# A session-graph recommender kernel: in each unit of the graph sum, TensorE adds up the unit before it ahead of multiplying its own one-hots with the table

## The chip, the cores and the metric

The kernel runs on one core of a Trainium2 chip. The metric is the device time in microseconds of one execution, from its start to its end; it is compared as a median of several executions. The profile is taken on one execution of the same program.

## What is computed

The reference does two rounds of a sparse product over a graph of 12,500 items and 200,000 edges, then scores 1024 sessions:

```python
def spmm(h):
    return segment_sum(adj_val[:, None] * h[adj_col], adj_row, num_segments=12500)
h = E; acc = E                      # E: 12500 x 128, float32
for _ in range(2):
    h = l2norm(spmm(h)); acc = acc + h
graph_item_embs = acc / 3
...
scores = 12.0 * l2norm(sess_emb) @ l2norm(graph_item_embs).T   # 1024 x 12500
```

`sess_emb` comes from an attention over the 50 items of a session (tanh, sigmoid, a few 128-wide products). The change touches only the sparse product.

## The kernel before

The edges are sorted by row. Two rounds ("layers" 0 and 1) each walk over all edges in 17 **periods** of 11,520 edges, behind a short head. A period holds 6 direct groups and 3 parts.

A **direct group** has 1024 edges. GpSimd fetches their table rows by 8 indirect DMAs (line 648), VectorE makes 8 selection matrices (L1402), and TensorE multiplies them (`sum_group`, L738, 8 products). ScalarE's copy of the indices for the set after next (L1048) waits for the group's sum. There are three sets of buffers. One more indirect DMA per period fetches the edges that did not fit (the "spill").

A **part** has 1792 edges whose rows TensorE takes out of a copy of the table in SBUF (`gnat_b`), with no DMA. A part is cut into 7 **units** of 4, 4, 3, 4, 3, 4, 3 chunks, 21 units a period. A unit `u` passes through these steps:

- `spread_columns(u)` on TensorE (L748) spreads the column numbers of the unit into the bank `pm`; ScalarE's `distances` (L1063) and `one_hots` (L1082) turn them into one-hots `oh`.
- `block_rows(u)` on TensorE (L759) multiplies those one-hots with the table, four products of 32 columns a chunk, into the one bank `py[0]` (`brow_ps`). It waits for `oh_ready` and for `brow_ready` of unit u-1, that is, for the bank to be read out.
- `copy_rows(u)` on ScalarE reads that bank into `brows`: in layer 0 as one multiplication a chunk (L1075), in layer 1 as one copy (L1071).
- `block_sums(u)` on TensorE (L771, and L775 for the spill) multiplies `brows` with VectorE's `bsel` (L1433 in layer 0, L1429 in layer 1) and adds up a part in one bank. It waits for `copy_rows(u)` and `bsel`.

The order on each engine is the order of the code; the engines meet only at semaphores. TensorE's `unit(u)` issues the spread of u+1 first. `copy_rows` of unit 0 has a wait of its own: since 21 is odd, units 20 and 0 share a buffer of `brows`, so it waits for `block_sums(20)` of the period before (`bsummed`, t+1). The direct groups stand in front of units 0, 3, 7, 10, 14 and 17 (`units_of`).

In layer 0 the engines also sort the parts of the next period between the units: TensorE at unit 4 (`order`, L795), at units 11 to 15 (`ninths`, L802, which VectorE feeds by L1510 and L1512), at 16 (L808, L812) and at 17 (L815). VectorE's heavy part of it (`pairs` to `slots`) lies at units 4 to 10. Quads of finished rows are worked off at some units once ready (L856 and L868 on TensorE at units 3 and 12, and in layer 1 at 8 and 17 too).

Of the kernel before, what the change touches and what calls it, by code (L numbers as in the profile page):

```python
# [19 lines left out]
def session_graph_scores(nc, items, inputs, alias, adj_row, adj_col, adj_val, E, pos_emb,  # L20
# [93 lines left out]
    with ExitStack() as ctx:  # L114
# [263 lines left out]
        def unit_at(layer, u):  # L378

            return layer * PERIODS * UNITS + u  # L380

        def chunks(u):

            first, end = (-(-CH * x // PU) for x in (u % PU, u % PU + 1))
            return range(u // PU * CH + first, u // PU * CH + end)

        def with_spill(u):

            return u % PU == PU - 1

        def selects_done(layer, u):

            return layer * PERIODS * SELECTS + u // PU * (CH + 1) - (-CH * (u % PU) // PU)
# [43 lines left out]
        def part_bank_free(layer, i, k, first):  # L437

            return add_place(layer, i, (0, DIRECT_ADD[1], DIRECT_ADD[3])[k], first) + 1
# [288 lines left out]
        def _(pe):  # L728
# [13 lines left out]
            def spread_columns(layer, i, u):  # L742
                t = i * UNITS + unit_at(layer, u)
                if layer == 0 and u == 0:
                    pe.wait_ge(sorted_groups, i + 1)
                pe.wait_ge(dist_done, t + 1)
                for c, b in enumerate(chunks(u)):
                    last = mm(bcol_ps[:, c * P:(c + 1) * P], pick16[:, b:b + 1].broadcast_to([P, P]),  # L748
                              bcol[:, bass.ds(i * P, P)], start=True, stop=True)
                last.then_inc(bcol_spread, 1)  # L750

            def block_rows(layer, i, u):
                t = i * UNITS + unit_at(layer, u)
                pe.wait_ge(oh_ready, t + 2)
                pe.wait_ge(brow_ready, t + 1)
                for c, b in enumerate(chunks(u)):
                    for j in range(LANES):
                        at = slice(j * TILE, (j + 1) * TILE)
                        last = mm(brow_ps[at, c * D:(c + 1) * D], oh[:, u % 2, c * P + j * TILE:c * P + (j + 1) * TILE],  # L759
                                  gnat_b[:, min(b % CH * LANES + j, BLK - 1), :], start=True, stop=True,  # L760
                                  tile_position=(0, j * TILE))
                last.then_inc(brow_gathered, 1)

            def block_sums(layer, i, u, first):
                t = i * UNITS + unit_at(layer, u)
                pe.wait_ge(brow_ready, t + 2)
                if u % PU == 0:
                    pe.wait_ge(acc_done, part_bank_free(layer, i, u // PU, first))
                pe.wait_ge(bsel_ready, i * SELECTS + selects_done(layer, u + 1))
                for c, b in enumerate(chunks(u)):  # L770
                    last = mm(banks[PART_BANK[u // PU]], brows[:, u % 2, c * D:(c + 1) * D], bsel[:, u % 2, c, :],  # L771
                              start=b % CH == 0, stop=False)
                if with_spill(u):
                    pe.wait_ge(spill_landed, 16 * (layer * PERIODS + i + 1))
                    last = mm(banks[PART_BANK[u // PU]], spill[:, (layer * PERIODS + i) % 2, :], bsel[:, u % 2, CU - 1, :],  # L775
                              start=False, stop=True)
                last.then_inc(bsummed, 1)

            def unit(layer, i, u, first, final):
                if u + 1 < UNITS:  # L780
                    spread_columns(layer, i, u + 1)
                elif not final:
                    spread_columns(layer, i + 1, 0)
                block_rows(layer, i, u)
                if u:
                    block_sums(layer, i, u - 1, first)
                elif not first:
                    block_sums(layer, i - 1, UNITS - 1, False)

            def sort_sums(n, m, when):  # L790
                if when["order"] == m:
                    pe.wait_ge(sort_step, sort_at(n, S_HOT))
                    hot = block_hot.rearrange("p (a r) b -> p r a b", r=BQ)
                    for r in range(BQ):
                        last = mm(order_ps, before, hot[:, r, :, :], start=r == 0, stop=r == BQ - 1)  # L795
                    last.then_inc(order_done, 1)
                for e in when["ninths"].get(m, ()):
                    pe.wait_ge(sort_step, sort_at(n, S_RANK + 2 * (e + 1)))
                    for c in range(PIECE):
                        a, r = divmod(e * PIECE + c, BQ)  # L800
                        half = r % 2 * HALF
                        last = mm(halves_ps[half:half + HALF, a, :], recs[:, e % 2, c, :], slot_hot[:, e % 2, c, :],  # L802
                                  start=r < 2, stop=r >= BQ - 2, tile_position=(0, half))
                    last.then_inc(ninth_done, 1)
                if when["fold"] == m:
                    pe.wait_ge(halves_copied, n + 1)
                    for a in range(PART):
                        last = mm(slots_ps[:, a, :, :], folded[:, a, :], fold[:, 0:2 * CH], start=True, stop=True)  # L808
                    last.then_inc(slots_done, 1)
                if when["bad"] == m:  # L810
                    pe.wait_ge(sort_step, sort_at(n, S_RANK))
                    mm(bad_ps, every, bad16, start=True, stop=True).then_inc(bad_done, 1)  # L812
                if when["decode"] == m:
                    pe.wait_ge(sort_step, sort_at(n, S_PLACE))
                    tr(place_ps, place_f, ident[:, :]).then_inc(place_done, 1)  # L815
# [86 lines left out]
            def period(layer, i, first=False, final=False):  # L902
                if not first:
                    if layer == 0:
                        pe.wait_ge(sorted_groups, i + 1)
                    ready = ready_quads(pe, i)
                for m in range(DIRECT):
                    sum_group(layer, DIRECT_BANK[m], (ALONE + m) % SETS, direct_use(layer, i, m),
                              bank_free(layer, i, m, first))
                    for u in units_of(m):  # L910
                        unit(layer, i, u, first, final)
                        if layer == 0 and not final:
                            sort_sums(i + 1, u, SORT)
                        if not first:
                            quad_steps(ready, layer, i, u)
# [945 lines left out]
```

## Time and profile before

| | us |
|---|---|
| median of 3 executions (2885.12 to 2896.91) | 2893.51 |
| the profiled execution's own time | 2896.21 |
| its span, first to last instruction | 2894.4 |
| TensorE busy in the span | 2505.5 (87%) |
| VectorE busy | 2017.8 (70%) |
| GpSimd busy | 1969.4 (68%) |
| ScalarE busy | 1766.0 (61%) |

The profiled execution stands 2.7 us above the median. Layer 0 fills the span up to about 1385 us, layer 1 up to about 2515 us, and the sessions the rest. Busy time of TensorE counts its products; a line "L759 ... x32" is a run of 32 product instructions (each float32 product is two).

### The profile page before, as it was taken

To read this page: it belongs to the slowest core of one execution; us is meant where nothing else is said; L and a number is where in the kernel's file an instruction comes from. 1 tells how busy PE (TensorE), PEld (TensorE's weight loads), DVE (VectorE), ACT (ScalarE), POOL (GpSimd) and SP (SyncE) were. 2 spreads that over 40 slices of the span, in tenths; PEclk is the share of its full clock that TensorE was granted. 3 is DMA by queue.
4 is the path that set the end of the run, shared out by engine and by line. 5 is a ranking of instruction groups with operands and counts; after the bars stand their busy time and mean duration, and the time that the engine had idled before them with its cause. 6 is when DMAs were issued, how large, how long until landed. Compare 5 with 4: busy or idle time off the path is not lost.

```text
span 2894.4 us, 93784 instructions
## 1 busy us (share of the span) xinstructions
PE 2505.5 (87%) x34877; PEld 2051.6 (71%) x34878; DVE 2017.8 (70%) x6234; ACT 1766.0 (61%) x4447; POOL 1969.4 (68%) x1940
## 2 busy tenths in 40 slices
PE   3888889988888988889599999999999999757888
PEld 2777777777777777778378888888888888624444
DVE  6787887777777778775357877777776666525554
ACT  1566667666666666667156766666766666534554
POOL 6777766666666666665477777777777777467740
PEclk9999999999999999999699999999999999857999
DMA  7412211111111111111522222222222222211434
GB/s 144 64 50 51 53 47 49 46 48 47 45 51 48 47 51 48 51 46 47 136 54 62 76 62 69 62 69 61 71 66 61 69 69 61 52 50 52 139 122 178
DMA packets 177953, 193.51 MB, mean 67 GB/s; under 512 B 97374, under 2 KB 136248, under 8 KB 177496
## 3 DMA queue, kind: packets, MB, share of 16 engines
q0 software_dynamic: 61824, 126.67, 17.3%
q1 hardware_dynamic: 115672, 60.75, 7.6%
q8 instruction: 286, 4.69, 0.7%
q14 instruction: 171, 1.40, 0.2%
HBM read 148.77 MB, written 38.51 MB: 65 GB/s over the span
## 4 chain that ended last, share of the span: by engine, by line
PE 36%; POOL 30%; issue 15%; DVE 11%; ACT 6%; DVEq 1%; SPq 1%; DMA 1%; POOLq 0%; ACTq 0%
POOL arena L648 29%; PE py L759 8%; PE win L738 5%; PE win L771 5%; PE pt L802 4%; PE py L771 3%; ACT stages L1075 2%; DVE arena L1402 2%; PE py L958 2%; PE pt L949 2%; PE pm L748 2%; DVE stages L1433 2%; DVE temps L1476 2%; DVE temps L1510 1%; DVE small L1512 1%
## 5 line engine op out<-in xcount | busy, mean ns | idle before, releaser
L648 POOL DMA_INDIRECT arena<-in_L_rec_E,idx_ring x849 | 923.8, 1088 | 410.7 <-issue 237.1
L648 POOL DMA_INDIRECT arena<-h_scratch,idx_ring x849 | 814.4, 959 | 301.3 <-issue 258.4
L759 PE MATMUL py<-gnat,arena 128*32 128x128 f32 x20400 | 718.5, 279 | 73.6 <-ACT stages L1075 49.6
L1063 ACT ACTIVATE arena<-pm,stages 128x512 f16<-128x512 f32 (+1 forms) x714 | 459.5, 644 | 309.7 <-PE pm L748 299.0
L759 PEld LDWEIGHTS py<-gnat,arena 128*32 128x32 f32 x20400 | 529.4, 111 | 158.9 <-issue 91.4
L1429 DVE TENSOR_SCALAR stages<-arena,stages 128x128 f32<-128x128 f32 x1275 | 364.3, 365 | 234.1 <-PE win L771 115.1
L771 PE MATMUL win<-stages 128*128 128x128 f32 x3400 | 508.1, 290 | 20.3 <-DVE stages L1433 9.7
L771 PEld LDWEIGHTS win<-stages 128*128 128x128 f32 x3400 | 418.0, 192 | 117.3 <-issue 95.2
L1082 ACT ACTIVATE arena<-arena,stages 128x512 f32<-128x512 f16 (+1 forms) x714 | 483.6, 677 | 22.3
L1402 DVE TENSOR_SCALAR arena<-arena 128x128 f32<-128x128 f32 x1712 | 462.7, 362 | 40.7 <-PE win L738 31.6
L738 PE MATMUL win<-arena 128*128 128x128 f32 x2852 | 392.5, 287 | 67.5 <-DMA arena<-h_scratch,idx_ring 47.8
L738 PEld LDWEIGHTS win<-arena 128*128 128x128 f32 x2852 | 353.0, 197 | 92.6 <-DMA arena<-h_scratch,idx_ring 55.2
L1075 ACT ACTIVATE stages<-py,stages 128x128 f32<-128x128 f32 x1275 | 363.6, 362 | 33.0 <-PE py L759 21.3
L1048 ACT COPY idx_ring<-arena 128x8 int32<-128x8 int32 (+1 forms) x214 | 41.9, 197 | 502.0 <-PE win L738 406.3
L1433 DVE TENSOR_TENSOR stages<-arena,stages 128x512 f32<-128x512 f32 (+1 forms) x357 | 223.1, 632 | 160.3 <-PE py L771 82.3
L748 PE MATMUL pm<-bcol,stages 128*128 128x128 f16 x2550 | 263.3, 222 | 0.6 <-DVEq L1543 0.6
L771 PE MATMUL py<-stages 128*128 128x128 f32 x1700 | 253.2, 290 | 0.1
L771 PEld LDWEIGHTS py<-stages 128*128 128x128 f32 x1700 | 208.0, 191 | 47.4 <-issue 47.3
L748 PEld LDWEIGHTS pm<-bcol,stages 128*128 128x128 f16 x2550 | 200.5, 99 | 22.6 <-issue 14.0
L802 PE MATMUL pt<-temps,small 128*64 128x128 f32 x1428 | 145.6, 314 | 79.4 <-DVE small L1512 78.7
L1510 DVE TENSOR_TENSOR temps<-arena,eslot 128x384 f32<-128x384 f32 x238 | 132.3, 556 | 103.0 <-PE pt L802 99.7
L1071 ACT COPY stages<-py 128x512 f32<-128x512 f32 (+1 forms) x357 | 186.6, 523 | 16.9 <-PE py L775 9.3
(241 smaller groups left out, 2643.7 us busy)
## 6 DMA issues: line engine op xcount, KB each, us to landing
scores<-stages SPq DMA_DIRECT2D x24, 768.0 KB, 3.4
arena<-in_L_rec_E,idx_ring POOLq DMA_INDIRECT x849, 2.5
arena<-h_scratch,idx_ring POOLq DMA_INDIRECT x849, 2.6
h_scratch<-temps SPq DMA_DIRECT2D x24, 256.0 KB
small<-in_L_rec_E SPq DMA_DIRECT2D x24, 256.0 KB
g_scratch<-temps SPq DMA_DIRECT2D x24, 256.0 KB
scores<-arena SPq DMA_DIRECT2D x8, 768.0 KB, 5.1
arena<-g_scratch,cidx POOLq DMA_INDIRECT x100, 2.5
```

Source lines behind the costliest of these rows:

```text
L648: nc.gpsimd.indirect_dma_start(dst, None, src, bass.IndirectOffsetOnAxis(ap=index, axis=0)).then_inc(s, 16)
L738: last = mm(banks[bank], gath[0:parts, s, :], sel[0:parts, s, :], start=k == 0, stop=k == columns - 1)
L748: last = mm(bcol_ps[:, c * P:(c + 1) * P], pick16[:, b:b + 1].broadcast_to([P, P]), bcol[:, bass.ds(i * P, P)], start=True, stop=True)
L759: last = mm(brow_ps[at, c * D:(c + 1) * D], oh[:, u % 2, c * P + j * TILE:c * P + (j + 1) * TILE], gnat_b[:, min(b % CH * LANES + j, BLK - ...
L771: last = mm(banks[PART_BANK[u // PU]], brows[:, u % 2, c * D:(c + 1) * D], bsel[:, u % 2, c, :], start=b % CH == 0, stop=False)
L802: last = mm(halves_ps[half:half + HALF, a, :], recs[:, e % 2, c, :], slot_hot[:, e % 2, c, :], start=r < 2, stop=r >= BQ - 2, tile_positio ...
L1063: nc.scalar.activation(dist[:, 0:n], bcol_ps[:, 0:n], ACT.Abs, bias=minus_lane).then_inc(dist_done, 1)
L1075: last = nc.scalar.mul(brows[:, u % 2, at], brow_ps[:, at], bval[:, bass.ds(i * CHUNKS + b, 1)])
L1082: nc.scalar.activation(oh[:, u % 2, 0:n], dist[:, 0:n], ACT.Relu, bias=plus_one[:, 0:1], scale=-1.0).then_inc(oh_ready, 1)
L1402: v.tensor_scalar(sel[:, j * Q + k, :], iota[:, 0:W], rowrel[:, bass.ds(c + k, 1)], val[:, bass.ds(c + k, 1)], ALU.is_equal, ALU.mult).the ...
L1429: v.tensor_scalar(bsel[:, u % 2, c, :], iota, brow[:, at], bval[:, at], ALU.is_equal, ALU.mult).then_inc(bsel_ready, 1)
L1433: v.tensor_tensor(bsel[:, u % 2, 0:n, :], iota.unsqueeze(1).broadcast_to([P, n, W]), brow[:, bass.ds(i * CHUNKS + b, n)].unsqueeze(2).broa ...
```

## The change

`block_sums(u-1)` now comes ahead of `block_rows(u)` in TensorE's `unit`. Nothing else differs: no instruction is added or removed, and the lists of ScalarE, VectorE, GpSimd and SyncE are the same.

```diff
                 elif not final:
                     spread_columns(layer, i + 1, 0)
-                block_rows(layer, i, u)
                 if u:
                     block_sums(layer, i, u - 1, first)
                 elif not first:
                     block_sums(layer, i - 1, UNITS - 1, False)
+                block_rows(layer, i, u)
```

First place: TensorE in layer 0, units 17 to 20 of the first period, behind the direct group of unit 17 (L738). L815 is a step of the sort. Before:

```order
L738 MATMUL win<-arena 128x128 x8
L748 MATMUL pm<-bcol,stages 128x128 x3
L759 MATMUL py<-gnat,arena 32x128 x16
L771 MATMUL py<-stages 128x128 x3
L815 MATMUL pt<-ident,arena 128x128
L748 MATMUL pm<-bcol,stages 128x128 x4
L759 MATMUL py<-gnat,arena 32x128 x12
L771 MATMUL py<-stages 128x128 x4
L748 MATMUL pm<-bcol,stages 128x128 x3
L759 MATMUL py<-gnat,arena 32x128 x16
```

The same place in the changed kernel:

```order
L738 MATMUL win<-arena 128x128 x8
L748 MATMUL pm<-bcol,stages 128x128 x3
L771 MATMUL py<-stages 128x128 x3
L759 MATMUL py<-gnat,arena 32x128 x16
L815 MATMUL pt<-ident,arena 128x128
L748 MATMUL pm<-bcol,stages 128x128 x4
L771 MATMUL py<-stages 128x128 x4
L759 MATMUL py<-gnat,arena 32x128 x12
L748 MATMUL pm<-bcol,stages 128x128 x3
L771 MATMUL py<-stages 128x128 x3
```

Between a unit's L759 and the L771 that uses its copied result stood another unit's L771 and a spread (L748); now only the spread stands there, where neither a group nor a step of the sort comes between.

Second place: TensorE at the seam between two periods, units 0 to 2 of the second period. L775 closes the last part of the period before. Before:

```order
L738 MATMUL win<-arena 128x128 x8
L748 MATMUL pm<-bcol,stages 128x128 x4
L759 MATMUL py<-gnat,arena 32x128 x16
L771 MATMUL py<-stages 128x128 x3
L775 MATMUL py<-stages 128x128
L748 MATMUL pm<-bcol,stages 128x128 x3
L759 MATMUL py<-gnat,arena 32x128 x16
L771 MATMUL win<-stages 128x128 x4
```

The same place in the changed kernel:

```order
L738 MATMUL win<-arena 128x128 x8
L748 MATMUL pm<-bcol,stages 128x128 x4
L771 MATMUL py<-stages 128x128 x3
L775 MATMUL py<-stages 128x128
L759 MATMUL py<-gnat,arena 32x128 x16
L748 MATMUL pm<-bcol,stages 128x128 x3
L771 MATMUL win<-stages 128x128 x4
L759 MATMUL py<-gnat,arena 32x128 x16
```

Here the sum of unit 20 (L771, L775) moved ahead of the first product of the new period (L759).

Third place: ScalarE at the same seam, in both kernels alike. L1056 is the copy for the spill, L1063 the distances, L1082 the one-hots, L1075 the copy of the rows:

```order
L1048 COPY idx_ring<-arena 128x8
L1056 COPY stages<-stages 128x1
L1063 ACTIVATE arena<-pm,stages 128x512
L1082 ACTIVATE arena<-arena,stages 128x512
L1075 ACTIVATE stages<-py,stages 128x128 x4
L1063 ACTIVATE arena<-pm,stages 128x384
L1082 ACTIVATE arena<-arena,stages 128x384
```

ScalarE copies the rows of a unit (L1075) behind the one-hots of the next, as before.

## Rows read from the trace of the kernel before

**Rows 1.** The page, first part: engine, busy us (share of span), instructions.
```profile
PE 2505.5 (87%) x34877; PEld 2051.6 (71%) x34878; DVE 2017.8 (70%) x6234; ACT 1766.0 (61%) x4447; POOL 1969.4 (68%) x1940
```

**Rows 2.** Stretches of layer 0 and layer 1: busy us (instructions), clock share, DMA.
```profile
700.00:1350.00 650.00, 581.19 (x8748) 493.01 (x8738) 501.02 (x1355) 430.86 (x1178) 445.13 (x415) 0.97 0.19 49
...
1900.00:2400.00 500.00, 471.00 (x7536) 409.10 (x7537) 361.91 (x1264) 337.85 (x790) 380.25 (x394) 1.00 0.26 67
```

**Rows 3.** What TensorE waited for, layer 0, 700 to 1350: us, times, longest.
```profile
PE pt L802 <- DVE small L1512: 32.1, 41, 1.8
PE py L759 <- ACT stages L1075: 25.6, 52, 1.3
```

**Rows 4.** What TensorE waited for, layer 1, 1900 to 2400.
```profile
PE py L759 <- ACT stages L1071: 10.9, 16, 0.7
PE win L738 <- DMA arena<-h_scratch,idx_ring: 9.4, 18, 1.1
PE py L738 <- DMA arena<-h_scratch,idx_ring: 7.0, 11, 0.8
```

**Rows 5.** What GpSimd waited for in the same stretch of layer 1.
```profile
POOL arena L648 <- issue: 117.6, 386, 0.3
```

**Rows 6.** Timeline in layer 1, consecutive units without a group between: start, us, engine.
```profile
1808.45 0.33 PE L748 MATMUL pm<-bcol,stages 128*128 128x128 f16 x3
...
1808.71 1.08 PE L759 MATMUL py<-gnat,arena 128*32 128x128 f32 x32
...
1809.72 1.16 PE L771 MATMUL py<-stages 128*128 128x128 f32 x8
1809.95 0.56 ACT L1071 COPY stages<-py 128x512 f32<-128x512 f32 x1
...
1810.71 0.39 PE L748 MATMUL pm<-bcol,stages 128*128 128x128 f16 x4
...
1811.03 0.86 PE L759 MATMUL py<-gnat,arena 128*32 128x128 f32 x24
...
1811.82 1.16 PE L771 MATMUL py<-stages 128*128 128x128 f32 x8
...
1812.49 0.46 ACT L1071 COPY stages<-py 128x384 f32<-128x384 f32 x1
```

**Rows 7.** Timeline in layer 1 at unit 3, where a quad stands.
```profile
2025.39 0.60 PE L856 MATMUL pt<-ident,temps 128*128 128x128 f32 x4
2025.83 0.39 PE L748 MATMUL pm<-bcol,stages 128*128 128x128 f16 x4
```

**Rows 8.** Timeline in layer 0, unit 19 to unit 1 over a period's seam.
```profile
777.01 0.86 PE L759 MATMUL py<-gnat,arena 128*32 128x128 f32 x24 [0.26 <-ACT stages L1075]
...
777.93 0.88 ACT L1075 ACTIVATE stages<-py,stages 128x128 f32<-128x128 f32 x3 [0.45 <-PE py L759]
...
783.17 1.14 ACT L1075 ACTIVATE stages<-py,stages 128x128 f32<-128x128 f32 x4 [0.72 <-PE py L775]
...
784.46 1.08 PE L759 MATMUL py<-gnat,arena 128*32 128x128 f32 x32 [1.22 <-ACT stages L1075]
...
785.60 1.14 ACT L1075 ACTIVATE stages<-py,stages 128x128 f32<-128x128 f32 x4 [0.16 <-PE py L759]
```

**Rows 9.** Timeline of TensorE in layer 0, units 11 and 12.
```profile
739.70 1.13 PE L771 MATMUL win<-stages 128*128 128x128 f32 x8 [1.25 <-DVE stages L1433]
742.67 1.81 PE L802 MATMUL pt<-temps,small 128*64 128x128 f32 x12 [1.84 <-DVE small L1512]
...
746.14 1.94 PE L759 MATMUL py<-gnat,arena 128*32 128x128 f32 x32
748.01 1.07 PE L771 MATMUL win<-stages 128*128 128x128 f32 x6
```

**Rows 10.** TensorE alone, behind those waits and at the seam: busy, granted clock, DMA.
```profile
784.00:788.00 4.00, 3.51 (x70) 1.00 0.28 49
...
744.00:748.20 4.20, 4.02 (x46) 0.50 0.17 47
```

## Prediction

> **What bounds the kernel now.** I first read the busy shares of the page: TensorE is busy 87% of the span, far ahead of the others [rows 1]. An average says little, so next came the stretches of each layer. In layer 0 TensorE is busy 581 of 650 us, in layer 1 471 of 500, GpSimd 380 of 500 [rows 2]. Then the waits of each engine there. In layer 1 GpSimd waits for nothing but its own issue gaps: 386 gaps make 117.6 us, and 380.25 + 117.6 fills the 500 us [rows 2, 5]. So layer 1 goes at GpSimd's pace: 394 gathers in 500 us, 49 to a period, make 8.04 periods of 62.2 us. TensorE is close behind. It waits 9.4 + 7.0 us for gathers in that stretch [rows 4], 2.0 us a period; its own work with its waits on ScalarE takes 60.2 us. Layer 0 has no such pacer: 415 gathers are 8.5 periods of 76.7 us, and GpSimd is busy for only 445 of 650 us [rows 2]. There TensorE waits for the other two engines: 32.1 us for VectorE's feed of the ninths, 25.6 us for ScalarE's copy of the rows, 3.0 us a period [rows 3].
>
> The timelines give the unit's cycle. In layer 1 (unit with four chunks) the product L759 starts at 1808.71, the sum L771 1.01 us later, the next spread 0.99 after that, the next L759 0.32 after that [rows 6]. TensorE never stops: 2.3 us a unit. ScalarE's copy of that unit starts at 1809.95, ends at 1810.51, and the next L759 could have gone 0.5 us earlier. The copy hides behind the *other* unit's sum.
>
> **The change part by part.** No work is added. What moves is the cover of the copy. TensorE needs `copy_rows(u)` at the same place as before, right behind the spread of u+2: it was L759 of u+1 that waited for the bank, now it is L771 of u that waits for the data. But the product that starts the copy now comes one sum later, so between product and need lies only the spread.
>
> From the start of a product of four chunks to the start of its copy, when ScalarE is free, it takes 1.14 us (784.46 to 785.60), with three chunks 0.92 (777.01 to 777.93) [rows 8]. The copy takes 1.14 or 0.88 in layer 0 [rows 8], 0.56 or 0.46 in layer 1 [rows 6]. From its end to TensorE's start I take 0.15 (783.17 + 1.14 = 784.31 to 784.46) [rows 8]. TensorE spends meanwhile 1.01 us (or 0.79, from 1811.03 to 1811.82) on the product and about 0.29 on the spread [rows 6]. The stall in an uncovered unit:
>
> - layer 1, four chunks: 1.14 + 0.56 + 0.15 - 1.01 - 0.29 = 0.55; three chunks: 0.92 + 0.46 + 0.15 - 0.79 - 0.29 = 0.45.
> - layer 0: 1.14 + 1.14 + 0.15 - 1.30 = 1.13; three chunks: 0.92 + 0.88 + 0.15 - 1.08 = 0.87.
>
> ScalarE is free in time: distances and one-hots of the next unit follow the last copy and take about 1.3 us, while sum and product take 2.0. Units 2, 6, 9, 13, 16 and 20 have a direct group behind the product, about 1.8 us of cover, so they cost nothing. Unit 0 costs nothing new: its copy waited for the sum of unit 20, and TensorE already stood 1.22 us [rows 8]; the earlier sum ends that wait, the short cover makes a stall of 1.13: -0.1. That leaves 14 units a period, 11 with four chunks and 3 with three.
>
> **Layer 1.** 11 x 0.55 + 3 x 0.45 = 7.4 us a period. Off this: 0.1 for unit 0; about three quads, each 0.44 of cover [rows 7], 1.2; and the 10.9 us in 8.04 periods that TensorE already waits for the same copy [rows 4], 1.4, which the new stalls swallow. Net 4.7. Only what exceeds the 2.0 us of waiting for gathers shows: 60.2 + 4.7 = 64.9 against 62.2, +2.7 a period, 16 paced periods, **+43 us**. Ends: 0 if GpSimd's pace holds, 4.7 x 17 = 80 if its cover is useless.
>
> **Layer 0**, fifteen full periods. I walked through one, 711 to 789 us. (a) Units 0 to 3: 1.0 us lost at unit 1, 0.7 at unit 3. But VectorE's sorting starts when `bsel(4)` is free, that is after sum 2, which comes 1.0 us earlier in its unit; so VectorE starts on time. (b) Units 5 to 10: the stalls at 5, 7, 8 and 10, less about 0.3 that already stands at two or three of them (as 0.26 at unit 20) [rows 8], bring TensorE 4.4 us behind at the place of sum 10. It had 1.25 + 1.84 us of waiting for VectorE there [rows 9], and 3.1 vanish into it: +1.1 at the first ninth, where VectorE, waiting for two late sums itself, is 0.9 late too. (c) Today those 3.1 us of idleness bring the clock down: 744.0 to 748.2 runs at 0.50, the 1.2 GHz level [rows 10], and a product of 1.01 us takes 1.87 (746.14 to 748.01) [rows 9]. Summed over ninths, spread, product and sum that is about 2.2 us a period. With the stalls spread out in pieces of 1.1, I expect the clock to stay at 2.4 GHz here: -2.2. A piece of 1.22 us did not lower it today: 784 to 788 us runs at 1.00 [rows 8, 10]. (d) Units 11 to 14 are covered by ninths, unit 15 nearly (+0.3); units 17, 18 and 19 are not: 1.13 + 0.87 + 1.13, less 0.5 to 1.0 already there, +2.15. Sum: 1.1 - 2.2 + 0.3 + 2.15 = **+1.3 a period, +20 us** in fifteen. Ends: with the dip of the clock as today 3.5 x 15 = 53; with nothing in the shadow 11 x 1.13 + 3 x 0.87 less 3.0 and the units that the sort covers, about 5 x 15 = 75.
>
> The last period of layer 0 has no sort and so no cover by it: 11 x 1.13 + 3 x 0.87, less 0.8 for quads and 3.0 of old waits, **+11**. Sessions: unchanged.
>
> Sum: 43 + 20 + 11 = +74 us. The profiled execution would go from 2896 to 2970, the median from 2893.5 to **2967**.
>
> **A rule against this reading.** The new stalls are short and many. The rows show an idle piece of 1.22 us after which the clock is still full, and two pieces of 1.25 and 1.84 us after which it is at half [rows 8 to 10]. The Trainium skill, "TensorE: Matmul & The Clock Gate", section "A second HAM failure mode: psum-queue depth-cycling", tells of a kernel whose many small idles between groups of matmuls made the clock swing between its levels. By such swings the sum would be rival C's; the trace so far has no run of stalls as dense as the new one.
>
> **The rivals.**
>
> A. *Nothing hides*: the dip stays, VectorE is delayed by as much as TensorE, the gathers' slack gives little. +80 in layer 1, +60 in layer 0, +11: about 3045. For it: engines that wait for one another in turns seldom give back slack in full. Against: GpSimd's pace in layer 1 is a firm floor [rows 5]. Chance 0.15.
>
> B. *The stalls lie in the shadow*: in layer 1 the added stalls stay under the 2.0 us a period, in layer 0 the gain of the clock balances them: about 2895. It needs 4.7 to be 2.0, so fewer than half of my uncovered units. Chance 0.07.
>
> C. *The clock falls*: with 1.1 idle in 3.2 us at units 5 to 10 and 17 to 1, TensorE falls to 1.2 GHz for some 15 us of work a period in layer 0; a product then costs 1.87 instead of 1.01 [rows 9], so half of the 15 us is lost again, about 7 x 16 = 112 us: about 3080. Chance 0.08.
>
> D. *Faster*: the earlier sum frees VectorE's buffers 1.0 us earlier, and its busy stretch of sorting from unit 4 to 11 sets layer 0. If everything TensorE loses lies in its shadow, a period loses 1.0 and the 2.2 us of the dip: -3.2 x 16 = -51, layer 1 at GpSimd's pace: about 2842. It decides if the stalls at 17 to 19 do not appear and those before the ninths stay under 3.1 us. Chance 0.04.
>
> The forecast has 0.66.
>
> **How the numbers follow.** 2967 is the likeliest case. Its own range is 2925 (VectorE and GpSimd hide half) to 3020. The whole range takes in most of A: 2915 to 3050, leaving out B, C and D, 0.19. About 0.5% (14 us) is what a measurement of this kernel can tell from no change: faster 0.05 (D and a little of B), the same 0.07, slower 0.88.
>
> **What the profile of the changed kernel would show.** TensorE waits at L771 for L1075 and L1071, not at L759: near 0.5 us a time in layer 1, near 1.1 in layer 0, about ten times a period in layer 1. Its waits for gathers in layer 1 are nearly gone, and GpSimd waits for ScalarE's L1048. A period of layer 1 takes near 65 us. In layer 0 the wait at L802 is shorter and the granted clock is 1.00 at the ninths. Unit 1's stall stays near 1.1. ScalarE waits at L1071 and L1075 for L759. I am wrong if L771 finds its copy done in uncovered units (stall price), if gathers still pace layer 1 (slack), or if the granted clock in layer 0 falls below 0.9 (rival C).

## The result and the profile after

The changed kernel takes 2985.98 us (2980.54 to 2989.69), the kernel before 2892.52 in the same rounds: a ratio of 1.0324, 95% interval 1.0297 to 1.0351, or 93 us more. The forecast was 2967. The sign and the mechanism came out, and the size was 19 us short: 74 us more were forecast.

The chain of work that ended last, from the page before, and then from the page of the changed kernel its busy time and its chain:

```profile
PE 36%; POOL 30%; issue 15%; DVE 11%; ACT 6%; DVEq 1%; SPq 1%; DMA 1%; POOLq 0%; ACTq 0%
```

```profile
PE 2507.0 (84%) x34877; PEld 2018.3 (68%) x34878; DVE 2016.5 (68%) x6234; ACT 1804.1 (60%) x4447; POOL 1950.6 (65%) x1940
...
PE 71%; ACT 12%; issue 6%; DVE 5%; POOL 3%; DVEq 1%; SPq 1%; DMA 0%; ACTq 0%; POOLq 0%
```

TensorE is busy as long as before [rows 1], in a longer span. ScalarE now carries 12% of the chain instead of 6% and GpSimd 3% instead of 30%: a copy has come into the path, and the gathers have all but left it.

**Where the time went.** Two marks divide the span: the tail group of each layer (the L738 with 64 partitions), and the copy for the spill (L1056), which stands at the start of a period. Before, from the timelines of TensorE and ScalarE (the last two rows give first and last start):

```profile
1384.97 0.48 PE L738 MATMUL win<-arena 64*128 64x128 f32 x2
2514.32 0.48 PE L738 MATMUL win<-arena 64*128 64x128 f32 x2
L1056 ACT COPY stages<-stages x1: 187/187/187, 85.0 to 85.0; 128x1 int32<-128x1 int32 x1
L1056 ACT COPY stages<-stages x1: 186/186/186, 1323.6 to 1323.6; 128x1 int32<-128x1 int32 x1
```

The same marks after:

```profile
1425.21 0.49 PE L738 MATMUL win<-arena 64*128 64x128 f32 x2
2597.96 0.49 PE L738 MATMUL win<-arena 64*128 64x128 f32 x2
L1056 ACT COPY stages<-stages x1: 187/187/187, 83.4 to 83.4; 128x1 int32<-128x1 int32 x1
L1056 ACT COPY stages<-stages x1: 186/186/186, 1352.6 to 1352.6; 128x1 int32<-128x1 int32 x1
```

| | before | after | difference | forecast |
|---|---|---|---|---|
| start to first period | 85.0 | 83.4 | -1.6 | 0 |
| layer 0, one of 16 periods | 77.4 | 79.3 | +1.9, in all +30.6 | +20 (15 periods) |
| layer 0, last period | 61.4 | 72.6 | +11.2 | +11 |
| layer 1, tail to tail | 1129.4 | 1172.8 | +43.4 | +43 |
| sessions | 380.1 | 385.7 | +5.6 | 0 |
| span | 2894.4 | 2983.7 | +89.3 | +74 |

**Where in a period of layer 0.** Four starts on TensorE cut a period: the group of unit 0, the first ninth (L802), the group of unit 17, and the group of unit 0 of the next period. In one period before they stand at 701.42, 742.67 [rows 9], 767.78 and 778.80:

```profile
701.42 1.95 PE L738 MATMUL win<-arena 128*128 128x128 f32 x16
...
767.78 2.03 PE L738 MATMUL win<-arena 128*128 128x128 f32 x16
...
778.80 1.95 PE L738 MATMUL win<-arena 128*128 128x128 f32 x16
```

In the same period after they stand at 715.84, 758.62 (shown below, under the dip of the clock), 781.47 and 794.74:

```profile
715.84 2.02 PE L738 MATMUL win<-arena 128*128 128x128 f32 x16
...
781.47 2.03 PE L738 MATMUL win<-arena 128*128 128x128 f32 x16
...
794.74 2.02 PE L738 MATMUL win<-arena 128*128 128x128 f32 x16
```

The same four starts in all 16 periods give these means, in us:

| | before | after | difference | forecast |
|---|---|---|---|---|
| unit 0 to the first ninth | 41.26 | 42.87 | +1.61 | +1.1 |
| first ninth to unit 17 | 25.25 | 23.25 | -2.00 | -2.2 + 0.3 |
| unit 17 to the next unit 0 | 11.02 | 13.31 | +2.29 | +2.15 |

The new stalls stand in the first and the last stretch; the middle one, with the ninths, became shorter.

**The stall.** What TensorE waited for after the change, layer 0 first (700 to 1350 us), then layer 1 (1950 to 2450): total us, times, longest.

```profile
PE win L771 <- ACT stages L1075: 49.3, 56, 1.0
PE py L771 <- ACT stages L1075: 22.0, 27, 0.9
PE pt L802 <- DVE small L1512: 22.0, 35, 0.7
```

```profile
PE win L771 <- ACT stages L1071: 22.4, 54, 0.6
PE py L771 <- ACT stages L1071: 12.5, 32, 0.9
```

In layer 0, 83 waits of nearly 0.9 us stand at the sum where 52 waits (25.6 us) stood at the product [rows 3]. In layer 1 the waits for gathers [rows 4] are no longer among TensorE's waits, and 86 waits for the copy have come, 11 a period. TensorE's timeline in layer 1, the sums of units 0 and 1 (start, us), answers to [rows 6]:

```profile
1952.65 1.16 PE L771 MATMUL win<-stages 128*128 128x128 f32 x8 [0.43 <-ACT stages L1071]
1953.74 1.08 PE L759 MATMUL py<-gnat,arena 128*32 128x128 f32 x32
1954.76 0.40 PE L748 MATMUL pm<-bcol,stages 128*128 128x128 f16 x4
1955.53 1.16 PE L771 MATMUL win<-stages 128*128 128x128 f32 x8 [0.38 <-ACT stages L1071]
```

From sum to sum takes 2.88 us. Before, a unit of this size (product of 32, spread, sum of 8) took 1.01 + 0.99 + 0.32 = 2.32 [rows 6]: +0.56, priced at 0.55. The same in layer 0, over the seam of a period; it answers to [rows 8]:

```profile
797.87 1.08 PE L759 MATMUL py<-gnat,arena 128*32 128x128 f32 x32
798.88 0.34 PE L748 MATMUL pm<-bcol,stages 128*128 128x128 f16 x3
800.21 1.16 PE L771 MATMUL win<-stages 128*128 128x128 f32 x8 [0.99 <-ACT stages L1075]
801.30 1.08 PE L759 MATMUL py<-gnat,arena 128*32 128x128 f32 x32
...
803.64 1.16 PE L771 MATMUL win<-stages 128*128 128x128 f32 x8 [0.93 <-ACT stages L1075]
```

From product to product is 3.43 us against 2.32: +1.11, priced at 1.13. The bracket shows only 0.93 to 0.99, as it counts from the modelled end of the spread's products. Compare starts, not brackets.

That both totals came out to 0.02 us has some luck in it. From the start of a product to the sum that waits for its copy takes 1.79 us in layer 1 (1953.74 to 1955.53) and 2.34 in layer 0 (801.30 to 803.64); the price added up 1.14 + 0.56 + 0.15 = 1.85 and 1.14 + 1.14 + 0.15 = 2.43. And the sum, which now stands ahead of a product, takes 1.09 us from start to start (1952.65 to 1953.74) instead of 0.99, which the price left out.

**The slack in layer 1.** GpSimd's waits, 1950 to 2450 us, answer to [rows 5]:

```profile
POOL arena L648 <- issue: 107.1, 351, 0.4
POOL stages L648 <- ACT stages L1056: 14.2, 8, 2.6
POOL arena L648 <- ACT idx_ring L1048: 14.0, 19, 2.7
```

GpSimd, which waited for nothing but its own issue, now waits 28 us for ScalarE: the pace has passed to TensorE. The stretches, with the granted clock as the third number from the end, answer to [rows 2]:

```profile
700.00:1350.00 650.00, 555.86 (x8513) 465.72 (x8514) 494.85 (x1353) 425.76 (x1135) 424.73 (x403) 1.00 0.19 47
1950.00:2450.00 500.00, 460.86 (x7242) 390.40 (x7241) 348.44 (x1215) 334.13 (x760) 365.46 (x378) 1.00 0.26 63
```

378 gathers in 500 us are 7.71 periods of 64.8 us; 65 was foretold.

**The dip of the clock.** Layer 0 now runs at 1.00 instead of 0.97, though TensorE idles more. Units 11 and 12, which answer to [rows 9]:

```profile
757.82 0.86 PE L759 MATMUL py<-gnat,arena 128*32 128x128 f32 x24
758.62 0.88 PE L802 MATMUL pt<-temps,small 128*64 128x128 f32 x12
760.14 0.65 PE L802 MATMUL pt<-temps,small 128*64 128x128 f32 x6 [0.65 <-DVE small L1512]
```

The first ninths follow the product without a pause and take 0.88 us, where they came after 1.84 us of waiting and took 1.81 [rows 9]. TensorE arrives late, and VectorE is ready. In the trace before, the clock fell to half around the first ninth in every one of the 16 periods; in the changed kernel it is full from 85 us to the end of layer 0.

### The profile page after: what moved, and what is told of

It is laid out like the page before. It is cut to its first block, busy times and chain, and to the rows that moved or that the text cites. A ratio compares the mean times of both kernels' runs of the same rounds, so it can differ in the third digit from the quotient of the medians.

```text
span 2983.7 us, 93784 instructions
## 1 busy us (share of the span) xinstructions
PE 2507.0 (84%) x34877; PEld 2018.3 (68%) x34878; DVE 2016.5 (68%) x6234; ACT 1804.1 (60%) x4447; POOL 1950.6 (65%) x1940
## 4 chain that ended last, share of the span: by engine, by line
PE 71%; ACT 12%; issue 6%; DVE 5%; POOL 3%; DVEq 1%; SPq 1%; DMA 0%; ACTq 0%; POOLq 0%
PE py L759 20%; PE win L771 15%; PE win L738 11%; PE py L771 7%; ACT stages L1075 5%; ACT stages L1071 3%; PE pt L802 3%; POOL arena L648 3%; PE py L738 2%; PE pm L748 2%; PE py L958 2%; PE pt L949 2%; PE pt L795 1%; ACT temps L1105 1%; PE win L967 1%
## 5 line engine op out<-in xcount | busy, mean ns | idle before, releaser
L648 POOL DMA_INDIRECT arena<-in_L_rec_E,idx_ring x849 | 903.5, 1064 | 420.7 <-issue 244.5
L759 PE MATMUL py<-gnat,arena 128*32 128x128 f32 x20400 | 706.6, 276 | 0.0
L771 PE MATMUL win<-stages 128*128 128x128 f32 x3400 | 497.1, 287 | 163.0 <-ACT stages L1075 107.8
L759 PEld LDWEIGHTS py<-gnat,arena 128*32 128x32 f32 x20400 | 514.6, 110 | 86.3 <-issue 0.4
L771 PEld LDWEIGHTS win<-stages 128*128 128x128 f32 x3400 | 416.3, 191 | 209.6 <-ACT stages L1075 129.0
L1075 ACT ACTIVATE stages<-py,stages 128x128 f32<-128x128 f32 x1275 | 368.6, 367 | 253.2 <-PE py L759 252.9
L1063 ACT ACTIVATE arena<-pm,stages 128x512 f16<-128x512 f32 (+1 forms) x714 | 462.0, 647 | 81.4 <-PE pm L748 79.3
L1082 ACT ACTIVATE arena<-arena,stages 128x512 f32<-128x512 f16 (+1 forms) x714 | 484.1, 678 | 22.2
L738 PE MATMUL win<-arena 128*128 128x128 f32 x2852 | 388.9, 289 | 46.1 <-DMA arena<-h_scratch,idx_ring 26.9
L738 PEld LDWEIGHTS win<-arena 128*128 128x128 f32 x2852 | 347.3, 197 | 87.5 <-issue 64.0
L1433 DVE TENSOR_TENSOR stages<-arena,stages 128x512 f32<-128x512 f32 (+1 forms) x357 | 223.2, 632 | 188.9 <-PE py L771 72.4
L771 PE MATMUL py<-stages 128*128 128x128 f32 x1700 | 248.5, 287 | 80.4 <-ACT stages L1075 45.0
L771 PEld LDWEIGHTS py<-stages 128*128 128x128 f32 x1700 | 207.9, 191 | 106.4 <-ACT stages L1075 57.5
L748 PE MATMUL pm<-bcol,stages 128*128 128x128 f16 x2550 | 264.2, 221 | 0.6 <-DVEq L1543 0.6
L1048 ACT COPY idx_ring<-arena 128x8 int32<-128x8 int32 (+1 forms) x214 | 41.9, 197 | 337.8 <-PE win L738 278.2
L748 PEld LDWEIGHTS pm<-bcol,stages 128*128 128x128 f16 x2550 | 171.2, 98 | 84.8 <-issue 77.9
L802 PE MATMUL pt<-temps,small 128*64 128x128 f32 x1428 | 123.9, 286 | 59.3 <-DVE small L1512 58.9
```

The lines of the kernel that those rows point to most:

```text
L648: nc.gpsimd.indirect_dma_start(dst, None, src, bass.IndirectOffsetOnAxis(ap=index, axis=0)).then_inc(s, 16)
L738: last = mm(banks[bank], gath[0:parts, s, :], sel[0:parts, s, :], start=k == 0, stop=k == columns - 1)
L1063: nc.scalar.activation(dist[:, 0:n], bcol_ps[:, 0:n], ACT.Abs, bias=minus_lane).then_inc(dist_done, 1)
L1075: last = nc.scalar.mul(brows[:, u % 2, at], brow_ps[:, at], bval[:, bass.ds(i * CHUNKS + b, 1)])
L1082: nc.scalar.activation(oh[:, u % 2, 0:n], dist[:, 0:n], ACT.Relu, bias=plus_one[:, 0:1], scale=-1.0).then_inc(oh_ready, 1)
L1433: v.tensor_tensor(bsel[:, u % 2, 0:n, :], iota.unsqueeze(1).broadcast_to([P, n, W]), brow[:, bass.ds(i * CHUNKS + b, n)].unsqueeze(2).broa ...
```

## The experiments

Each kernel is the kernel before with the edit shown. In the kernels with the order switch, the numbers of the lines behind it are 4 higher, in the kernel with the filler 8. This is the switch, with the condition filled in per run:

```diff
+                sums_first = ...
+                if not sums_first:
+                    block_rows(layer, i, u)
                 if u:
                     block_sums(layer, i, u - 1, first)
                 elif not first:
                     block_sums(layer, i - 1, UNITS - 1, False)
+                if sums_first:
+                    block_rows(layer, i, u)
```

The table has the median time, its ratio to the kernel before on the same chip and in the same rounds (its medians there were 2887 to 2891 us), and from the profiled execution the end of layer 0 (its tail group), layer 1 from tail to tail, and the rest to the end of the span.

| run | time, us | ratio (95% interval) | layer 0 ends | layer 1 | sessions |
|---|---|---|---|---|---|
| before | 2892.5 | | 1385.0 | 1129.4 | 380.1 |
| changed | 2986.0 | 1.0324 (1.0297 to 1.0351) | 1425.2 | 1172.8 | 385.7 |
| new order in layer 0 | 2935.9 | 1.0157 (1.0117 to 1.0198) | 1425.6 | 1129.8 | 379.1 |
| new order in layer 1 | 2947.9 | 1.018 (1.0138 to 1.0222) | 1383.7 | 1173.8 | 389.8 |
| in covered units | 2878.0 | 0.9955 (0.9932 to 0.9977) | 1364.0 | 1129.4 | 377.4 |
| in uncovered units | 2965.9 | 1.0253 (1.0214 to 1.0293) | 1424.4 | 1163.7 | 377.3 |
| short copy, old order | 2866.7 | 0.993 (0.9906 to 0.9954) | 1360.5 | 1126.6 | 377.8 |
| short copy, new order | 2899.8 | 1.0038 (1.0017 to 1.0059) | 1343.3 | 1173.0 | 376.7 |
| filler | 2862.5 | 0.9905 (0.9878 to 0.9933) | 1355.5 | 1128.3 | 377.7 |
| alternating, covered units | 2859.2 | 0.9888 (0.9863 to 0.9913) | 1345.0 | 1128.0 | 392.5 |
| alternating buffer | 2877.7 | 0.9952 (0.993 to 0.9974) | 1366.9 | 1129.8 | 389.4 |
| three units in layer 1 | 2891.2 | 1.0007 (0.9985 to 1.0028) | 1383.2 | 1129.6 | 374.0 |
| all three | 2855.0 | 0.9885 (0.9854 to 0.9917) | 1345.0 | 1129.1 | 378.7 |

The three stretches of a period of layer 0, as cut above, mean of 16 periods in us:

| run | unit 0 to the first ninth | first ninth to unit 17 | unit 17 to the next unit 0 |
|---|---|---|---|
| before | 41.26 | 25.25 | 11.02 |
| changed | 42.87 | 23.25 | 13.31 |
| in covered units | 41.46 | 23.55 | 11.10 |
| in uncovered units | 42.58 | 23.50 | 13.24 |
| short copy, old order | 40.69 | 25.41 | 10.28 |
| short copy, new order | 39.96 | 23.04 | 11.79 |
| filler | 41.25 | 23.50 | 11.01 |
| alternating buffer | 40.47 | 25.03 | 11.01 |
| alternating, covered units | 40.67 | 23.30 | 11.09 |
| all three | 40.66 | 23.25 | 11.09 |

**The layers apart.** Condition `layer == 0`:

> The new order in layer 0 only, the old one in layer 1. Theory (the copy of the rows loses its cover in each layer by itself): layer 0 keeps the 42 us that it lost between the two traces, layer 1 returns to 1129 us from tail to tail: about 2893 + 42 = 2935, 2930 to 2940 if the sessions take as long as before, up to 2942 if they take the 5.6 us more that the changed kernel's trace shows there. Rival (the slowdown sits in layer 1 and what layer 0 shows is spread over by chance or by the clock): under 2910.

and `layer == 1`:

> The new order in layer 1 only. Theory: +43 us, 2937, and layer 0 as before with its dip of the clock. GpSimd's pace of 62.2 us a period gives way to TensorE's of about 65. Rival (the order costs ScalarE or GpSimd in layer 1 through a wait elsewhere, such as the copy for the spill): the same time, but the waits of TensorE at the sum then stay under 2 us a period. If the 5.6 us in the sessions belong to the order in layer 1, they show here as well, else in neither.

Each layer keeps its own loss: layer 0 ends 40.6 us later and layer 1 is back at 1129.8, and the other way round. As times of the whole kernel, 2936 fits; 2948 is 11 us over the expectation, of which the profiled execution puts 9.7 into the sessions, where the code is the same. The rival for layer 1, a wait elsewhere, falls: TensorE waits 21.6 + 13.5 us for the copy at the sum (1900 to 2400 us), as in the changed kernel with 22.4 + 12.5.

**Covered and uncovered units.** Condition `u in (2, 6, 9, 13, 16, 20) or (layer == 0 and not final and u in (4, 11, 12, 14, 15))`:

> The new order only in units that have a direct group or a step of the sort behind the product (units 2, 6, 9, 13, 16 and 20, and in layer 0 also 4, 11, 12, 14 and 15), the old order in all others. Theory (the loss comes from units in which nothing but a spread covers the copy): no loss, 2885 to 2897; perhaps a few us of gain, as VectorE's buffers come free earlier at those units. Rival (the earlier sum or the later product costs something in every unit, for instance by how weights load ahead): a loss in proportion, 10 or 11 units of 21, so 30 to 45 us, about 2930.

and its negation:

> The counterpart: the new order only in the other units. Theory: the whole loss, 2975 to 2990, at most a few us beside the changed kernel's 2986. Rival (a cost in every unit): half of it, about 2935.

This decides between a loss from the missing cover and a cost in every unit. With cover the new order costs nothing, it gains 12 us, 7 more than the expectation allowed; layer 0 is 21 us shorter in the trace. All of that lies behind the first ninth (23.55 against 25.25), where the filler below wins the same. The uncovered units alone bring 75 of the 93 us and all of layer 0's loss. The lower end of the expectation, 2975, was missed by 9 us. Against the changed kernel the trace is 9 us shorter in layer 1 and 8 us in the sessions, where the code is the same: once TensorE is the bound, the covered units cost a little too. The starts show how much. Ahead of a direct group stood a sum, and the group took 1.79 us (723.99 to 725.78); behind a product it takes 1.89 (751.52 to 753.41, in the changed kernel):

```profile
751.52 2.05 PE L738 MATMUL py<-arena 128*128 128x128 f32 x16
753.41 0.33 PE L748 MATMUL pm<-bcol,stages 128*128 128x128 f16 x3
```

```profile
723.99 1.95 PE L738 MATMUL win<-arena 128*128 128x128 f32 x16
725.78 0.39 PE L748 MATMUL pm<-bcol,stages 128*128 128x128 f16 x4
```

(the first fence is the changed kernel's, the second that of the kernel before). 0.1 us for six groups of 17 periods is 10 us. In layer 1 of the run with the old order in the covered units each group takes 1.79 us again, and a period takes 64.4 us on average instead of 65.0: six times 0.1.

**A short copy in layer 0.** The multiplication by the edge values is left out in layer 0, in the old order and in the new:

```diff
-                if layer:
+                if True:
                     nc.scalar.copy(brows[:, u % 2, 0:n], brow_ps[:, 0:n]).then_inc(brow_ready, 1)
```

> The old order; in layer 0 the rows are copied by one plain copy, as in layer 1, so the multiplication by the edge values is left out there (the copy takes 0.56 us instead of 1.14). Theory: layer 0 loses its waits of TensorE for this copy, about 3 us a period, of which some vanish in VectorE's stretch: 2855 to 2880. It is the base for the next run.

> The new order with the same short copy in layer 0 (edge values left out there). Theory (the stall of an uncovered unit is the copy with its latencies less the spread): the stall at the sum in layer 0 falls from 0.93 to about 0.4 us, as in layer 1, and the new order costs only 50 to 65 us against the run before, 43 of it in layer 1. Rival (the stall comes from the later place of the product or from semaphores and not from the length of the copy): the stall stays over 0.7 and the difference over 80 us.

The waits of TensorE in the new order with the short copy, layer 0, 700 to 1300 us (ScalarE's copy is line 1075 here, the plain one):

```profile
PE win L771 <- ACT stages L1075: 19.3, 48, 0.6
PE py L771 <- ACT stages L1075: 7.4, 24, 0.4
```

72 waits of 0.37 us: the stall in layer 0 has shrunk to that of layer 1 with the copy's length, as the theory has it and the rival not. But the difference of the two orders is 33 us, less than the 50 to 65 expected, and layer 1 alone has 46 of it. In layer 0 the new order is now 17 us *faster* (1343.3 against 1360.5). With the stalls this small, what the order gives outweighs them: a period wins 0.7 us ahead of the first ninth, where TensorE waits for VectorE in both orders, and 2.4 behind it, where the clock no longer falls; it loses 1.5 at units 17 to 20. Rival D of the prediction is real as a term, and with the long copy it is outweighed.

**The worth of the dip.** Products that nobody uses keep TensorE busy at unit 11 in the old order:

```diff
                 block_rows(layer, i, u)
+                if layer == 0 and not final and u == 11:
+                    fill(16)
...
+            def fill(count):
+                for _ in range(count):
+                    mm(win[1][:, 256:376], before, every[:, 0:120], start=False, stop=False)
...
+                if when is SORT and m == 11:
+                    fill(24)
                 for e in when["ninths"].get(m, ()):
```

> The old order, and in layer 0 at unit 11 of every sorting period 16 small float16 products behind the product of the rows and 24 ahead of the first ninth, into unused columns of a bank, where TensorE waits for VectorE for 1.25 and 1.84 us. They compute nothing that is used. Theory (the half clock behind these waits costs about 2.2 us a period, which the new order wins back by spreading its idle time): the granted clock stays at 1.00 and a period gets 1 to 2 us shorter, 16 to 35 us in all: 2857 to 2876. Rival (VectorE's feed sets the pace of the ninths and hides the half clock): no change within 8 us, or a few us slower by the fillers.

TensorE with the filler (L794), at unit 11 and 12:

```profile
723.10 1.01 PE L794 MATMUL win<-stages 128*128 128x120 f16 x16
724.37 1.13 PE L771 MATMUL win<-stages 128*128 128x128 f32 x8 [0.25 <-ACT stages L1083]
725.33 1.42 PE L794 MATMUL win<-stages 128*128 128x120 f16 x24
727.33 1.34 PE L810 MATMUL pt<-temps,small 128*64 128x128 f32 x12 [0.57 <-DVE small L1520]
...
729.71 1.08 PE L759 MATMUL py<-gnat,arena 128*32 128x128 f32 x32
730.72 0.94 PE L771 MATMUL win<-stages 128*128 128x128 f32 x6
```

and the granted clock there (third number from the end):

```profile
724.00:728.00 4.00, 3.16 (x41) 1.00 0.19 49
728.00:732.00 4.00, 3.79 (x61) 1.00 0.22 53
```

The clock stays up, the product of unit 12 takes 1.01 us from start to start instead of 1.87, and the kernel is 0.95% faster, about 27 us (25 by the medians). That is 1.7 us for each of 16 periods, and the stretches show it where it was expected: 23.50 against 25.25 us behind the first ninth, and nothing in the other two. VectorE's feed does not hide the half clock.

**The slack of layer 1.** Condition `layer == 1 and u in (1, 5, 15)`:

> The new order at units 1, 5 and 15 of layer 1 only, three uncovered units, about 1.4 us of new stalls a period. Theory (GpSimd's gathers pace layer 1 and TensorE has 2.0 us a period to spare): nothing shows, layer 1 stays at 1128 to 1131 us from tail to tail, the time within 5 us of before. Rival (each stall shows in proportion, 43 us for 14 units): 9 us in layer 1.

Nothing shows: 1129.6 us. TensorE's waits for gathers have fallen from 16.4 us in 500 [rows 4] to 7.0 (1950 to 2450 us; L1075 is the plain copy here, L1433 the selection of layer 1):

```profile
PE py L759 <- ACT stages L1075: 13.2, 24, 0.7
PE win L771 <- DVE stages L1433: 10.1, 8, 1.6
PE win L738 <- DMA arena<-h_scratch,idx_ring: 5.1, 11, 1.8
PE py L738 <- DMA arena<-h_scratch,idx_ring: 1.9, 4, 0.8
```

So the gathers did pace layer 1, and the first microseconds lost by TensorE are free. Part of the new wait stands at VectorE's selection, which was not foreseen.

**Versions that beat both.** The copy of unit 0 waits for the sum of unit 20 only because 21 is odd. An index by the running unit frees it; ScalarE writes to `brows[:, k, ...]` in place of `u % 2`:

```diff
-                    last = mm(banks[PART_BANK[u // PU]], brows[:, u % 2, c * D:(c + 1) * D], bsel[:, u % 2, c, :],
+                    last = mm(banks[PART_BANK[u // PU]], brows[:, (layer + i + u) % 2, c * D:(c + 1) * D], bsel[:, u % 2, c, :],
...
-                act.wait_ge(bsummed, t + (1 if u == 0 else 0))
+                act.wait_ge(bsummed, t)
+                k = (layer + x + u) % 2
```

With the covered units, then by itself, then with the covered units (but 11) and the filler:

> The new order only in covered units, and the buffers of the copied rows alternate through the period's seam (their index follows the running number of the unit), so that the copy of unit 0 no longer waits for the sum of unit 20. Theory: the stall of 1.22 us in layer 0 and 0.65 in layer 1 at unit 1 falls to about 0.3 and 0; in layer 1 GpSimd's pace hides it, in layer 0 up to 0.9 us a period are won, 10 to 15 us on top of the covered units' 12: 2862 to 2870. Rival (VectorE, whose own selection buffers still wait for the sum of unit 20, sets the seam): 2876 to 2880, no more than the covered units alone.

> The alternating buffer of the copied rows alone, old order everywhere. Theory: layer 0 gains up to 0.9 us a period at unit 1, less what VectorE's stretch swallows: 2872 to 2882. Rival (the seam is set by VectorE's own buffers): 2885 to 2890.

> The version that the runs point to: the new order in covered units but unit 11, the alternating buffer of the copied rows, and the filler products at unit 11 in the old order. Theory (dip of the clock, seam and early sums are separate terms): the filler's 25 us and the 28 us of the alternating buffer with the covered units overlap only in the part of the covered units' gain that comes from VectorE starting early: 2835 to 2850. Rival (all of them work on the same wait for VectorE ahead of the ninths): no better than the best of the two alone, 2858 to 2863.

Alone it gains 0.5%, with the covered units 1.1%: 2859 us, 4% less than the changed kernel and 3 us better than expected. The filler adds nothing to that, and the 2835 to 2850 expected of all three were missed. Layer 0 ends at 1345.0 with and without it. The time is the rival's, but the stretches show another reason than one wait for all three. The buffer wins 0.8 us ahead of the first ninth (40.47 against 41.26), by itself and in company. The covered units and the filler win the same 1.7 to 2.0 us behind it, and only once. 2855 and 2859 lie within each other's intervals; the plain one, without products for nothing, is the version to keep.

## Why the prediction was right in kind and 19 us short

**The bound and the paces.** Right. Layer 1 went at GpSimd's pace with about 2 us a period to spare: three new stalls vanished there, fourteen did not.

**The price of a stall.** Right, with luck in the last hundredths: 0.55 and 1.13 foretold, 0.56 and 1.11 by the starts. The short copy shows that its size is the copy's.

**Which units pay.** Right: the uncovered ones, by the two switched kernels. That the covered ones "cost nothing" missed 0.1 us a group.

**Layer 1, +43, and the last period, +11.** Both as measured, 43.4 and 11.2. Some of the first is luck: the 9 us that covered units cost once TensorE is the bound were not in the sum.

**Layer 0, +1.3 a period.** The step that failed in size: measured 1.9, 10.6 us more in all. Two terms were mis-sized. The first is (b), "+1.1 at the first ninth": the first ninth came 1.61 us later. The waits that swallowed the stalls were 3.0 us on average, much as read, but 4.4 - 3.1 is 1.3 and not 1.1, and three direct groups on the way, each 0.1 longer behind a product, were left out. With the old order in the covered units that stretch is 0.29 us shorter (42.58 against 42.87). The second is the number of periods: 16 stand ahead of the last one, not fifteen, and all 16 have the ninths. The rest, +2.29 for +2.15 at units 17 to 20, is small.

The clock's term came out, also with some luck. (c) expected -2.2 and (d) +0.3 for unit 15, -1.9 in all; the stretch behind the first ninth became 2.00 us shorter. The filler, which changes nothing but the idle time there, wins 1.75, so the dip alone was worth less than 2.2, and the +0.3 did not appear. The dip went, the wait at the ninths shrank, unit 1 kept its stall (0.99).

**"Sessions: unchanged."** In the trace they take 5.6 us more. The granted clock there differs, before (first fence) and after (second), in stretches at the same distance from the layer's end, busy us and clock:

```profile
2610.00:2700.00 90.00, 72.82 (x286) 0.81 0.25 77
```

```profile
2694.00:2784.00 90.00, 74.09 (x257) 0.72 0.24 70
```

Over thirteen kernels with the same session code this part took 374.0 to 392.5 us, with no bond to the order: 377.3 for the new order in uncovered units, 392.5 for the fastest but one. So it scatters from run to run by more than what the forecast missed here. Whether the change shifts it on average stays open. The remaining 4 of the 19 us is the difference between the medians (93 us) and the two traces (89).

**The rivals.** A (3045, nothing hides) is out: the slack was used in both layers. B is out, the stalls exceed the shadow. C is out: the clock of layer 0 rose to 1.00. The Trainium skill ("TensorE: Matmul & The Clock Gate", "A second HAM failure mode: psum-queue depth-cycling") tells of a kernel in which many small idles made the clock swing; the trace does not agree for this one, with stalls of 0.9 to 1.0 us in cycles of 3.4. D is out as a whole and true as a term.

**The signs in the profile.** TensorE waits at L771, 11 times a period in layer 1, and the period is 64.8 us. One sign was incomplete: GpSimd waits not only for L1048 but as long for L1056, the copy for the spill.

## What to carry to other kernels

A result that another engine copies out of one bank needs other work of TensorE between its product and its next use. Swapping two steps with the same total can move that work to the wrong side, and the price per turn is the time from the product to the copy, plus the copy, plus the hand-over back to TensorE, less what still stands between. Reorder only the turns that have such cover: the same swap cost 3.2% everywhere and gained 0.5% in the right units. And look at what an idle stretch does to what comes behind it: 40 products that nobody uses won 0.95%. Two remedies for the same idle stretch do not add up.

## What the runs showed of the hardware that was not expected

Idle time in pieces of 0.9 to 1.0 us kept the granted clock at 1.00 over 650 us in which TensorE was 86% busy, while 1.25 and 1.84 us on both sides of one sum had lowered it with 89% busy. The distribution of idle time decided, not its sum. Nor do these runs give a limit for one wait: with the new order in covered units TensorE waits 2.09 us ahead of that sum and 1.05 ahead of the first ninth (in the period with its sum at 804.40 us), as long together, and there and in nine more of the 16 periods the clock stayed at 1.00.

A direct group of 16 products takes 1.89 us behind the 32-column products and 1.79 behind full ones; a sum of 8 ahead of them takes 1.09 us from start to start (1952.65 to 1953.74) against 0.99. What costs 0.1 us ahead of the 32-column products is only moved by the new order: a spread of 4 takes 0.32 us ahead of them (725.78 to 726.10, before) and 0.22 ahead of a sum (742.60 to 742.82, changed). The 0.1 us at the groups behind them is a real loss.
